# Second biases of the experts in a fused four-layer kernel: an fp32 product of 96 rows becomes one fp32r pass over high and low parts

## The diff under test

The 96 rows of the product are used for three sets of 32: high weights with high biases, high weights with low biases, low weights with high biases. The biases are loaded three times and split on VectorE in `split_experts`; the weights are written three times by `weigh`; the transposed weights are rounded to fp32r as they are copied, and VectorE subtracts to make the low set (`low_weight`). `turn_weight` moves from step 6 to step 5 and the copy of the turned weights on ScalarE from step 7 to step 6. GpSimd no longer zeroes the weight tiles.

```diff
 def split_experts():
-    nc.vector.tensor_copy(w1_hi, w1).then_inc(w1_high, 1)
-    dve.wait_ge(w1_high, 1)
+    nc.vector.tensor_copy(w1_hi, w1).then_inc(high_parts, 1)
+    dve.wait_ge(high_parts, 1)
     nc.vector.tensor_tensor(w1_lo, w1, w1_hi, ALU.subtract)
+    low_biases = slice(USED, 2 * USED)
+    nc.vector.tensor_copy(experts["b2_parts"][:, :], experts["b2"][:, :]).then_inc(high_parts, 1)
+    dve.wait_ge(high_parts, 2)
+    nc.vector.tensor_tensor(experts["b2_parts"][low_biases, :], experts["b2"][low_biases, :],
+                            experts["b2_parts"][low_biases, :].bitcast(F32), ALU.subtract)
...
 # last quad of the sigmoid attention
     last_part["copied_weight"](dve, 0)
+    last_part["low_weight"](dve, 0)
...
-PAD = 96
+USED = 32
+PRODUCTS = 3
+PAD = PRODUCTS * USED
...
-"b2": sb("b2", [PAD, GB * P]),
+"b2": sb("b2", [PAD, GB * P]), "b2_parts": sb("b2_parts", [PAD, GB * P], F32R),
...
-x["loads"] += [(x["b2"][j * E1:(j + 1) * E1, j * P:(j + 1) * P], b2) for j in range(GB)]
+x["loads"] += [(x["b2"][n * USED + j * E1:n * USED + (j + 1) * E1, j * P:(j + 1) * P], b2)
+               for n in range(PRODUCTS) for j in range(GB)]
...
-weight_t = two("weightt", [PAD, P])
+weight_t = two("weightt", [PAD, P], F32R)
...
 def gpsimd_program(pool):
-    for g in range(GROUPS):
-        nc.gpsimd.memset(weight[g][:, :], 0.0)
...
 # tensor_program
-    if x == 6 and g + 1 < GROUPS:
+    if x == 5 and g + 1 < GROUPS:
         turn_weight(pe, g + 1)
     if x == 7 and g + 1 < GROUPS:
         bias(pe, g + 1)
...
 # scalar_program
-    if x == 7 and g + 1 < GROUPS:
+    if x == 6 and g + 1 < GROUPS:
         turned_weight(g + 1)
...
+def low_weight(dve, g):
+    dve.wait_ge(weight_t_high, g + 1)
+    nc.vector.tensor_tensor(weight_t[g % 2][LOW_WEIGHTS, :], weight_bank[g][LOW_WEIGHTS, :],
+                            weight_t[g % 2][LOW_WEIGHTS, :].bitcast(F32), ALU.subtract).then_inc(weight_t_ready, 1)
...
 # weigh
-    nc.vector.tensor_tensor(weight[g][:, 0:GB * E1].rearrange("p (j e) -> p j e", j=GB), placed[p][:, :, :],
-                            wide(gate[p]), ALU.mult).then_inc(weight_ready, 1)
+    for n in range(PRODUCTS):
+        m = nc.vector.tensor_tensor(weight[g][:, n * USED:(n + 1) * USED].rearrange("p (j e) -> p j e", j=GB),
+                                    placed[p][:, :, :], wide(gate[p]), ALU.mult)
+    m.then_inc(weight_ready, 1)
...
 # vector_program
+    if x == 6 and g + 1 < GROUPS:
+        low_weight(dve, g + 1)
```

More of the change, by code:

```diff
@@ L609, in mix_and_sigmoid_attention @@
         experts_loaded = sem("experts_loaded")
-        w1_high = sem("w1_high")
+        high_parts = sem("high_parts")
         values_zeroed = sem("values_zeroed")
@@ L1231, in split_experts @@
                 dve.wait_ge(experts_loaded, 16 * EXPERT_LOADS)
-                nc.vector.tensor_copy(experts["w1_hi"][:, :], experts["w1"][:, :]).then_inc(w1_high, 1)
-                dve.wait_ge(w1_high, 1)
+                nc.vector.tensor_copy(experts["w1_hi"][:, :], experts["w1"][:, :]).then_inc(high_parts, 1)
+                dve.wait_ge(high_parts, 1)
                 nc.vector.tensor_tensor(experts["w1_lo"][:, :], experts["w1"][:, :],
                                         experts["w1_hi"][:, :].bitcast(F32), ALU.subtract)
+                low_biases = slice(USED, 2 * USED)
[3 more added lines that the diff above has]
+                                        experts["b2_parts"][low_biases, :].bitcast(F32), ALU.subtract)
             dve.wait_ge(values_zeroed, 2)
@@ L1402, in mixture_of_experts @@
     ident = consts_f[:, P:2 * P]
-    wr, br, b1s, b2s, w2s = (experts[name] for name in ("w_router", "b_router", "b1", "b2", "w2"))
+    wr, br, b1s, b2s, w2s = (experts[name] for name in ("w_router", "b_router", "b1", "b2_parts", "w2"))
+    LOW_WEIGHTS = slice(2 * USED, PAD)
     w1_hi, w1_lo = experts["w1_hi"], experts["w1_lo"]
@@ L1453, in mixture_of_experts @@
     weight_psum = sem("weight_psum")
+    weight_t_high = sem("weight_t_high")
     weight_t_ready = sem("weight_t_ready")
@@ L1611, in turned_weight @@
                 act.wait_ge(bias_psum, g - 1)
-            nc.scalar.activation(weight_t[g % 2][:, :], weight_bank[g], ACT.Copy).then_inc(weight_t_ready, 1)
+            nc.scalar.activation(weight_t[g % 2][:, :], weight_bank[g], ACT.Copy).then_inc(weight_t_high, 1)
         def copied_logits(g):
@@ L1658, in copied_weight @@
         dve.wait_ge(weight_psum, g + 1)
-        nc.vector.tensor_copy(weight_t[g % 2][:, :], weight_bank[g]).then_inc(weight_t_ready, 1)
+        nc.vector.tensor_copy(weight_t[g % 2][:, :], weight_bank[g]).then_inc(weight_t_high, 1)
+    def low_weight(dve, g):
+        dve.wait_ge(weight_t_high, g + 1)
+        nc.vector.tensor_tensor(weight_t[g % 2][LOW_WEIGHTS, :], weight_bank[g][LOW_WEIGHTS, :],
+                                weight_t[g % 2][LOW_WEIGHTS, :].bitcast(F32), ALU.subtract).then_inc(weight_t_ready, 1)
     def choose_logits(dve, g):
@@ L1815, in mixture_of_experts @@
             "choose_logits": choose_logits, "choose_expert": choose_expert, "scale": scale, "scaled_rows": scaled_rows, "accumulate": accumulate,
-            "weigh": weigh, "high_part": high_part, "low_part": low_part, "copied_weight": copied_weight,
+            "weigh": weigh, "high_part": high_part, "low_part": low_part, "copied_weight": copied_weight, "low_weight": low_weight,
             "routed": routed, "x3t_ready": x3t_ready, "logits_t_ready": logits_t_ready, "gxt_ready": gxt_ready}
```

## The program it belongs to

```python
logits = x @ Wr + br
probs = softmax(logits); gate = max(probs); idx = argmax(probs)
mask = one_hot(idx, E)
pos = cumsum(mask, axis=0) * mask
mask = mask * (pos < C)                       # C = N // E places per expert
gate = gate * sum(mask)
combine = (gate * one_hot(idx, E))[..., None] * one_hot(pos, C)
expert_in = einsum('nd,nec->ecd', x, combine)
h = relu(einsum('ecd,edf->ecf', expert_in, W1) + b1)
eo = einsum('ecf,efd->ecd', h, W2) + b2
out = einsum('ecd,nec->nd', eo, combine)      # then layernorm(x + out)
```

## The kernel as it stood

| | |
|---|---|
| time, median of 3 runs | 611.43 us (610.7 to 612.02) |
| profiled execution | 611.81 us, span 610.0 us |
| mean granted TensorE clock | 0.983 |
| PE busy | 566.6 us (93%) |
| DVE busy | 429.1 us (70%) |
| ACT busy | 443.2 us (73%) |
| POOL busy | 156.7 us (26%) |

### Its profile

How to read it: one execution, slowest core, us unless ns; L and a number is a source line. 1 busy time by engine, 2 the same in 40 slices (tenths; PEclk the granted TensorE clock), 3 DMA queues, 4 the chain that set the end, 5 groups by cost and what they waited for, 6 DMA issues and landing times. The chain is left out here.

```text
span 610.0 us, 12089 instructions
## 1 busy us (share of the span) xinstructions
PE 566.6 (93%) x4395; PEld 338.5 (55%) x4395; DVE 429.1 (70%) x1219; ACT 443.2 (73%) x794; POOL 156.7 (26%) x344
## 2 busy tenths in 40 slices
PE   6899999999999999999998899798898999999992
PEld 5565566556655665565554498533433333377882
DVE  4676866766676667766774438857777777778886
ACT  5877878787878788887885514588899999944440
POOL 0021111111121112011111212164484543432025
PEclk9999999999999999999997999999999999999997
DMA  6000000000000000000000030200000000000001
GB/s 211 1 1 2 0 2 2 2 2 1 0 2 2 1 2 1 2 1 1 1 2 2 1 134 2 72 1 1 2 2 1 2 1 2 2 2 2 1 2 69
DMA packets 4730, 8.14 MB, mean 13 GB/s; under 512 B 928, under 2 KB 3008, under 8 KB 4672
## 3 DMA queue, kind: packets, MB, share of 16 engines
q1 hardware_dynamic: 4672, 7.38, 3.6%
HBM read 6.33 MB, written 1.05 MB: 12 GB/s over the span
## 5 line engine op out<-in xcount | busy, mean ns | idle before, releaser
L302 ACT ACTIVATE a_e<-a_e,a_min 128x1024 f32<-128x1024 f32 (+7 forms) x256 | 195.3, 765 | 37.1 <-DVE a_min L365 36.3
L365 DVE CUSTOM_DVE_ANT_0 a_e<-psum,a_masks 128x1024 f32<-128x1024 f32 (+7 forms) x256 | 179.9, 754 | 42.9 <-PE psum L214 42.9
L229 PE MATMUL psum<-a_e,a_vs 128*64 128x512 f32 (+3 forms) x768 | 143.7, 501 | 6.3 <-POOL a_vs L436 5.5
L1029 ACT ACTIVATE z_t<-psum 128x1024 f32<-128x1024 f32 x144 | 134.4, 1047 | 9.9 <-PE psum L858 9.7
L436 POOL TENSOR_TENSOR a_vs<-a_v,a_rec 128x128 f32<-128x128 f32 x128 | 52.6, 411 | 294.2 <-DVE a_rec L373 204.5
L229 PEld LDWEIGHTS psum<-a_e,a_vs 128*64 128x64 f32 x768 | 47.6, 137 | 82.6 <-issue 43.8
L953 PE MATMUL psum<-z_t,m_v 128*32 128x512 f32 (+3 forms) x832 | 77.7, 474 | 5.6 <-DVE z_t L1202 4.1
L214 PE MATMUL psum<-a_qh,a_kh 64*128 64x384 f32 (+3 forms) x384 | 74.1, 381 | 1.8 <-DVE a_min L365 1.3
L214 PE MATMUL psum<-a_qh,a_kl 64*128 64x384 f32 (+3 forms) x384 | 66.5, 340 | 0.0
L214 PE MATMUL psum<-a_ql,a_kh 64*128 64x384 f32 (+3 forms) x384 | 66.5, 341 | 0.0
L214 PEld LDWEIGHTS psum<-a_qh,a_kh 64*128 64x128 f32 x384 | 36.5, 185 | 39.0 <-DVE a_min L365 20.3
(11 more groups left out here) (172 smaller groups left out, 802.7 us busy)
## 6 DMA issues: line engine op xcount, KB each, us to landing
m_work<-in_x_rows SPq DMA_DIRECT2D x2, 512.0 KB, 6.0
z_t<-in_w SPq DMA_DIRECT2D x2, 512.0 KB
out<-z_t SPq DMA_DIRECT2D x4, 256.0 KB, 2.0
z_t<-in_w_kq SPq DMA_DIRECT2D x1, 896.0 KB, 7.3
z_t<-in_x_t SPq DMA_DIRECT2D x2, 256.0 KB, 3.3
z_t<-in_w_v SPq DMA_DIRECT2D x1, 512.0 KB, 5.2
z_t<-in_x_t SPq DMA_DIRECT2D x1, 512.0 KB, 8.1
wo<-in_w_o SPq DMA_DIRECT2D x1, 512.0 KB, 8.7
```

What stands on the lines that cost most here:

```text
L229: m = pe.matmul(z_acc[h * DH0:(h + 1) * DH0, c0:c1], v_scaled[i][:, h, :], e[h][i][:, c0:c1], start=(PLACE[i] == 0), stop=True, skip_group ...
L302: nc.scalar.activation(e[h][i][:, :], e[h][i][:, :], ACT.Exp, bias=row_min[:, h, i:i + 1], scale=-1.0, accum_out=row_sum[:, h, i:i + 1]).t ...
L365: nc.vector.tensor_tensor_reduce(e[h][i][:, :], scored(s, what, i, h), masks[:, T - w:T], 1.0, LARGEST, ALU.add, ALU.min, row_min[:, h, i: ...
L1029: nc.scalar.activation(a[n % RING1][:, 2 * pair:2 * pair + 2, 0:width_of(t)], slot_of(s, t, pair), ACT.Sigmoid, scale=4.0 * DH1 ** -0.5).t ...
```

## Expected

TensorE's order, broken by VectorE's routing, was taken to bound the expert steps, VectorE the fifth quad's weight split. 0.95 + 0.35 + 0.25 - 0.63 + 0.1 (extra weights copies) = +1.0 us, giving 612.4 us, range 610.6 to 613.6.

## Measured

Change in run time: +0.59%.

The changed kernel takes 615.0 us, median of 17 runs (610.71 to 617.02); the kernel before, run beside it, 610.79 us (610.22 to 612.88). The ratio is 1.0059 (95% interval 1.0044 to 1.0073), so 2.7 to 4.5 us slower. The profiled execution took 614.04 us at a span of 612.2 us.

The account below looks back on a forecast made before the run.

Parts of the forecast that it names:

- no change: Whole kernel: a time within 0.2% of the kernel before, chance 0.50; faster had 0.12, slower 0.38.
- should fall into VectorE's idle time: Expert steps, VectorE: low_weight, three small subtractions, would run while VectorE idles; no time was added for it.
- Together the expert steps come out at zero: Expert steps, groups 1 to 3: +0.35, +0.25 and -0.63 us were taken to come out at zero together.
- The split: Fifth quad, VectorE: splitting 512 bias columns adds 0.95 us on the chain, half of each weight split, 0.3 and 0.6.
- The turned weights in group 1: Group 1: TensorE idles about 1.45 us for VectorE's weights; after later waits and the saved 0.63 us, +0.35 us net.
- The bias product: Expert steps, TensorE: one fp32r pass of 0.23 us replaces 0.86 us, 0.63 us less in each of three groups.
- Groups 2 and 3: Expert steps: group 2 idles 0.9 us less 0.63 saved, +0.25; in group 3 VectorE is ahead, so -0.63 us.

## Looking back

### Why the prediction was too small

It forecast 612.4 us (610.6 to 613.6): the direction was right, though half the chance lay on no change, and the size of +1.0 us against a measured 2.7 to 4.5 was not.

The main cause of the slowdown is that the saved time of the bias product was given back by new waits of TensorE for VectorE in the expert steps: 1.89 us were saved there, but turning the weights one step earlier cost 2.2, net of what later waits gave back, and the low weights, a small subtraction on VectorE that the product waits for, cost 1.35. The step that failed is that the low weights "should fall into VectorE's idle time", and with it "Together the expert steps come out at zero": they lost 1.63 us. With the turning of the weights put back one step and the low weights computed ahead of the norm statistics, and nothing else, the steps gained 0.86 us, and the kernel took 610.71 us in place of 615.0; 2.5 us of that difference lie in these steps. The other cause is the split of the biases on VectorE's part of the chain, in the fifth quad of the attention: 1.15 us, and in some executions 1.2 us more, most of it by TensorE's clock. Term by term:

- **The split, forecast 0.95 us.** Measured 1.15. The two instructions take 0.41 and 0.68 us; half of what the same work takes on the 128x1024 expert weights was nearly right. The chain passed over both, and with the split moved to idle time the fifth quad lost nothing.
- **The low weights, forecast at nothing.** In group 1 the subtraction takes 0.29 us, but VectorE has 1.2 us of norm statistics ahead of it in the same step. The weight load of the bias product came 1.05 us later by it, and TensorE stood 0.78 us. In group 3, with no statistics there, it still cost 0.30 us, as the subtraction stands behind the weighing of the step and ended 0.24 us after the load could have started; in group 2, where TensorE had just stood 0.88 us, nothing. The prediction had priced neither the instruction nor its place in VectorE's order. With the weights turned late again TensorE's wait in group 1 grew to 1.15 us. With the subtraction ahead of the statistics the load still came 0.23 us late in each group.
- **The turned weights in group 1, forecast +0.35 us net.** The terms that the forecast names come to +0.48 (1.45 less 0.12, 0.22 and 0.63), so the sum was off by 0.13. The wait was forecast at 1.45 us and measured at 1.47, and the net without the low weights was +0.47. Two misses cancel in it, which is luck: the turning took 0.31 us on the chain in place of 0.11, and later waits gave back 0.57, not 0.34. With the low weights' 1.05 group 1 lost 1.52.
- **The bias product, forecast 0.63 us less per group.** This held: from its weight load to the next product 0.43 to 0.44 us passed in groups 1 and 2 in place of 1.06. On the chain it shows as 0.24 us in group 2, where nothing held its load, and as 0.50 in groups 1 and 3, where the load waited for the low weights. The Trainium skill, in "FP8 and Floating Point Precision", TensorE Precision Notes, counts four passes for true fp32; the 0.86 us against 0.23 us of one pass is 3.7, so the trace roughly agrees.
- **Groups 2 and 3, forecast +0.25 and -0.63 us.** Measured +0.44 and -0.33. In group 2 the wait was 0.88 us, as forecast, and the turning behind it took 0.2 us more than before; in group 3 there was no wait for the turning, as forecast, and the 0.30 us are the low weights.
- **The clock, not in the prediction.** With the split on the chain TensorE stood 1.5 to 1.8 us for VectorE in the fifth quad, where it stood 0.38 before. Just behind, the granted clock was 0.57 to 0.65 over 4 us in three of the five profiles of kernels with the split in that place, and 1.00 in the two others. In the three the quad lost 2.3 to 2.4 us: the split's 1.15, 0.26 in a copy that ran beside a GpSimd subtraction, and 0.90 to 0.96 behind that, at the lower clock; in the two it lost 1.15. With the split out of the way the clock was 1.00 in both profiles taken.

From the fifth quad to the end the first profile of the changed kernel loses 2.85 us against the profile before (1.15 + 0.10 + 1.63, less 0.03 behind them), the second, with the lower clock, 4.08; the measured interval, 2.7 to 4.5, holds both. Which share of the executions had the lower clock there is not known, as only profiles show it; differences ahead of the fifth quad, up to 1.9 us against the profile before, also enter the medians.

The Trainium skill, in "TensorE: Matmul & The Clock Gate", Step-by-step, says that products stay in program order and only weight loads are pulled ahead. The trace agrees: for 1.47 us TensorE ran nothing of what stood behind the turning of the weights, and the hidden product that stood behind it started 0.07 us after it (551.35 and 551.42 us).

### What to carry to other kernels

An instruction that feeds another engine can cost what stands ahead of it in its own engine's order, not its own duration: 0.29 us of work delayed a weight load of TensorE by 1.05 us behind 1.2 us of norm statistics, and by 0.23 even with these out of the way. Before moving a consumer earlier, read on the producer's timeline when its input is written; a saving of 0.63 us per group can't pay for a wait of 1.5. When a saving seems to have shrunk, look at the timeline of weight loads too: waits of 0.15 to 0.22 us stood there and not on the products. Put one-time preparation where its engine is idle: the same two instructions cost 1.15 us or more on the chain and nothing 45 us later.

### What the runs showed of the hardware

A subtraction over 32 partitions takes as long as one over 128 at the same 512 columns: 0.68 us on 32x512 beside 0.68 us for the low part of the tokens on 128x512. A copy of 96x512 took 0.41 us.

TensorE's granted clock fell to its lower level right behind a single wait of 1.8 us in three profiles, and 0.90 to 0.96 us were lost at it, in a stage that TensorE does not bound alone. Behind waits of 1.5 us in two other profiles it stayed at the upper level; what decides between them the runs do not show.

In those three profiles the copy of 128x1024 took 0.94 or 0.95 us in place of 0.68: it started while a GpSimd subtraction was still running, and ended 0.56 us behind that one's end (480.30 and 480.86 us in the changed kernel's second profile). The Trainium skill, in "SBUF — State Buffer", SBUF: two separate sides, says that GpSimd and those VectorE instructions that need it share a pair of ports, as an exclusive lock for a whole instruction; the trace agrees in that the copy grew by 0.26 us only where the two met. Whether this copy is an instruction of that kind no run shows.
